# The self neighbour by chunk, and each output row of w1 once, in a fused window-graph and inverted-bottleneck kernel

## The diff under test

The self neighbour no longer goes through the gather. A third set of weights in `wVU` (the sum of the centre's and the neighbour's parts) is applied to `y` directly, once for every chunk of four pairs, as two jobs of the shared kind (`self_full`, `self_half`) with a GELU each, into a new tile `gself`; `maxima` takes the maximum of 8, and a new `join_self` on VectorE takes the maximum with `gself`, once a chunk. The `fc2` product waits for that join (`chunk_ready`).

w1 is computed once for each row: a strip computes 16 new rows, in parts of 8, and its first two rows are copied from the last two of the strip before, by GpSimd for the full groups (`keep`) and by two DMAs for the half group; the first strip of an image computes its row 0 in a part of its own and copies a row of zeros above it. The slots of w1's parts, of tap 0, of the second ReLU and of the taps, and the order of the taps of groups 2 to 4, are new.

```diff
-W1_AT = {-1: [(0, 0), (0, 1)], 0: [(0, 2), (1, 0)], 1: [(1, 1), (1, 2)], 2: [(2, 0), (2, 1), (2, 2)],
-         3: [(3, 0), (3, 1), (3, 2)], 4: [(4, 0), (4, 1)]}
-TAP0_AT = {4: [2], 5: [4]}
-TAP0_LATE = {0: [0], 1: [1], 4: [3]}
-RELU2_AT = {6: [0], 7: [1], 10: [2], 11: [3, 4]}
+W1_AT = {-1: [(0, 0), (0, 1), (0, 2)], 0: [(1, 0)], 1: [(1, 1), (1, 2)], 2: [(2, 0), (2, 1), (2, 2)],
+         3: [(3, 0), (3, 1), (3, 2)], 4: [(4, 0), (4, 2)]}
+KEEP_AT = {-2: (0, 1), 2: (2, 3)}
+UPPER_AT, LOWER_AT = {2: FULL}, {5: FULL}
+TAP0_AT = {}
+TAP0_LATE = {0: [0], 1: [1], 3: [2], 4: [3], 5: [4]}
+RELU2_AT = {6: [0], 7: [1], 9: [2], 10: [3], 11: [4]}
 W2_AT = {12: 0, 14: 1, 15: 2, 16: 3}
-TAP_COUNTS = [5, 4, 5, 5, 5, 5, 6, 5]
-ORDER = ('ssq', 'fc1', 'inv', 'fc2', 'w1', 'w2')
+TAP_COUNTS = [5, 5, 4, 5, 5, 6, 5, 5]
+SELF_AT = {2: 'self_half', 3: 'self_full', 4: 'self_half', 5: 'self_full'}
+ORDER = ('ssq', 'fc1', 'inv', 'self_full', 'self_half', 'fc2', 'w1', 'w2')
 ADD_AT = {o + 1: q for o, q in W2_AT.items() if q % 2 == 1}
 STORE_AT = {o + 2: q for o, q in W2_AT.items() if q % 2 == 1}
 FIRST = [(g, k) for k in range(1, TAPS) for g in (0, 1)]
-SECOND = [(g, k) for k in range(1, TAPS) for g in (2, 3, 4)]
+SECOND = [(2, 1), (3, 1), (2, 2), (3, 2), (4, 1), (2, 3), (3, 3), (4, 2), (2, 4), (4, 3), (3, 4), (2, 5), (4, 4), (3, 5),
+          (2, 6), (4, 5), (3, 6), (2, 7), (4, 6), (3, 7), (2, 8), (4, 7), (3, 8), (4, 8)]
...
+def w1_last(t, gr):
+
+    return (gr, 2 if t == 0 else 1 if gr < FULL else 0)
 
...
+    if p % SLOTS in SELF_AT and valid(b, B):
+        jobs.append((SELF_AT[p % SLOTS], b, p // PPC))
...
-        jobs += [("w1", t, s, part) for part in parts]
+        jobs += [("w1", t, s, part) for part in parts if part[1] < 2 or t == 0]
...
+                    for o, t, s, gr in due_in(UPPER_AT, b, p):
+                        if due(count := tap_number(s - 1, gr, TAPS - 1)):
+                            sp.wait_ge(tap_done, count)
+                        sp.sem_inc(sp_passed, 1)
+                        if t == 0:
+                            sp.dma_start(hpad[0:64, gr, 0, 1:W + 1], zrow[0:64, :]).then_inc(kept_half, 16)
+                        else:
+                            sp.dma_start(hpad[0:64, gr, 0:2, :], hpad[64:128, gr, 8:10, :]).then_inc(kept_half, 16)
+                    for o, t, s, gr in due_in(LOWER_AT, b, p):
+                        fb, fp = when(b, p, o - w1_slot(gr, 0))
+                        sp.wait_ge(misc_evac, job_at(fb, fp, "w1", (gr, 0)))
+                        sp.sem_inc(sp_passed, 1)
+                        sp.dma_start(hpad[64:128, gr, 0:2, :], hpad[0:64, gr, 8:10, :]).then_inc(kept_half, 16)
...
+            def keep(t, s, gr):
+
+                if due(count := tap_number(s - 1, gr, TAPS - 1)):
+                    pool.wait_ge(tap_done, count)
+                pool.sem_inc(pool_passed, 1)
+                if t == 0:
+                    nc.gpsimd.tensor_copy(hpad[:, gr, 0, 1:W + 1], zrow[:, :]).then_inc(kept, 1)
+                else:
+                    nc.gpsimd.tensor_copy(hpad[:, gr, 0:2, :], hpad[:, gr, STRIP:STRIP + 2, :]).then_inc(kept, 1)
...
+                elif kind == "self_full":
+                    bi, c = job[1:]
+                    last = nc.tensor.matmul(ps[:, :], wVU[:, 2, 0:ONE128], y[:, c, :], start=True, stop=True)
+                elif kind == "self_half":
+                    bi, c = job[1:]
+                    yc = y[:, c, :].rearrange("p (q win n) -> p q win n", q=PPC, win=2)
+                    for w in range(2):
+                        last = nc.tensor.matmul(ps[64 * w:64 * w + 64, 0:PPC * NODES].rearrange("p (q n) -> p q n", q=PPC),
+                                                wVU[:, 2, ONE128:O], yc[:, :, w, :], start=True, stop=True)
...
-                    top = STRIP * t - 1
-                    if gr < FULL:
-                        r0, r1 = 6 * m, 6 * m + 6
-                        lo, hi = max(top + r0, 0), min(top + r1, H)
-                        o = (lo - top - r0) * W
-                        last = nc.tensor.matmul(ps[:, o:o + (hi - lo) * W], w1T[:, gr * 128:(gr + 1) * 128],
+                    top = STRIP * t + 1
+                    if m == 2:
+                        n = 128 if gr < FULL else HALF
+                        last = nc.tensor.matmul(ps[0:n, 0:W], w1T[:, gr * 128:gr * 128 + n], x1[:, 0, :], start=True,
+                                                stop=True)
+                    elif gr < FULL:
+                        lo, hi = top + 8 * m, min(top + 8 * m + 8, H)
+                        last = nc.tensor.matmul(ps[:, 0:(hi - lo) * W], w1T[:, gr * 128:(gr + 1) * 128],
                                                 x1[:, lo:hi, :], start=True, stop=True)
                     else:
                         for u in range(2):
-                            first = top + 8 * u + 5 * m
-                            lo, hi = max(first, 0), min(first + 5, H)
-                            o = (lo - first) * W
-                            last = nc.tensor.matmul(ps[64 * u:64 * u + 64, o:o + (hi - lo) * W],
+                            lo, hi = top + 8 * u, min(top + 8 * u + 8, H)
+                            last = nc.tensor.matmul(ps[64 * u:64 * u + 64, 0:(hi - lo) * W],
                                                     w1T[:, FULL * 128:HID], x1[:, lo:hi, :], start=True, stop=True)
                 else:
                     t, s, q = job[1:]
...
-            def self_full(P, p):
-                r = p % 2
-                if due(count := P):
-                    pe.wait_ge(self_gelu, count)
-
-                pe.wait_ge(featT_evac, P + 3 if not isinstance(P, int) else min(P + 3, NPAIRS))
-                for w in range(2):
-                    nc.tensor.matmul(pself[:, 64 * w:64 * w + 64], VU[:, r, w, 0:ONE128], MV[:, r, w, KN * NODES:],
-                                     start=True, stop=True)
-
-            def self_half(P, p):
-                r = p % 2
-                for w in range(2):
-                    last = nc.tensor.matmul(pself[64 * w:64 * w + 64, 128:192], VU[:, r, w, ONE128:O],
-                                            MV[:, r, w, KN * NODES:], start=True, stop=True)
-                last.then_inc(self_ready, 1)
 
...
+                elif kind == "self_full" or kind == "self_half":
+                    bi, c = job[1:]
+                    if kind == "self_half":
+                        if due(count := CHUNKS * bi + c - 1):
+                            act.wait_ge(chunk_ready, count)
+                    if kind == "self_full":
+                        src = ps[:, :].rearrange("p (q win n) -> p q win n", q=PPC, win=2)
+                        dst = gself[:, c % 2, :, 0:2, :]
+                    else:
+                        src = ps[:, 0:PPC * NODES].rearrange("p (q n) -> p q n", q=PPC)
+                        dst = gself[:, c % 2, :, 2, :]
+                    nc.scalar.activation(dst, src, ACT.Gelu).then_inc(misc_evac, 1)
...
+                    if m == 2:
+                        h = 128 if gr < FULL else HALF
+                        nc.scalar.activation(hpad[0:h, gr, 1, 1:W + 1], ps[0:h, 0:W], ACT.Relu, bias=sh[0:h, :],
+                                             scale=sc[0:h, :]).then_inc(misc_evac, 1)
+                    elif gr < FULL or t < STRIPS - 1:
+                        if gr == FULL:
+                            act.wait_ge(kept_half, 32 * s + 16)
+                        elif m == 1:
+                            act.wait_ge(kept, FULL * s + gr + 1)
+                        r0 = 2 + 8 * m
+                        r1 = r0 + 8 - (m == 1 and t == STRIPS - 1)
+                        if m == 1 and t == STRIPS - 1:
                             nc.scalar.activation(hpad[:, gr, STRIP + 1, 1:W + 1], zrow[:, :], ACT.Copy)
-                        o = (r0 - 6 * m) * W
                         nc.scalar.activation(hpad[:, gr, r0:r1, 1:W + 1],
-                                             ps[:, o:o + (r1 - r0) * W].rearrange("p (row col) -> p row col", col=W),
+                                             ps[:, 0:(r1 - r0) * W].rearrange("p (row col) -> p row col", col=W),
                                              ACT.Relu, bias=sh, scale=sc).then_inc(misc_evac, 1)
...
-            def gelu_self(P, p):
-                act.wait_ge(self_ready, P + 1)
-                nc.scalar.activation(g[:, p % 2, :, :, KN],
-                                     pself[:, 0:192].rearrange("p (c n) -> p c n", c=3),
-                                     ACT.Gelu).then_inc(self_gelu, 1)
-
-            def tap0(b, p, o, t, gr):
-
-                m = 2 if gr < FULL else 1
-                fb, fp = when(b, p, o - w1_slot(gr, m))
-                act.wait_ge(misc_evac, job_at(fb, fp, "w1", (gr, m)))
+            def tap0(b, p, o, t, s, gr):
+                if gr < FULL:
+                    act.wait_ge(kept, FULL * s + gr + 1)
+                else:
+                    act.wait_ge(kept_half, 32 * s + 32)
+
```

(95 more changed lines are left out.)

## The computation

```python
# block 0, per 8x8 window of 64 nodes
y    = affine(conv1x1(x, fc1_w, fc1_b))             # 96 -> 96
idx  = 9 nearest nodes (self among them) by cosine distance
h    = gelu((concat[x_i, x_j - x_i] @ ew.T + eb) * es + et)   # 192 outputs per node and neighbour
h    = max over the 9 neighbours
x    = affine(conv1x1(h, fc2_w, fc2_b)) + x         # 192 -> 96
# block 1, per image
h    = relu(bn1(w1 @ x))                            # 96 -> 576
h    = relu(bn(depthwise 3x3(h, wd)))               # padding 1
x    = x + bn2(w2 @ h)                              # 576 -> 96
```

## The kernel as it stood

| | |
|---|---|
| time, median of 3 runs | 4308.5 us (4302.23 to 4312.94) |
| time of the profiled execution | 4302.27 us |
| span of the profiled execution | 4300.5 us |
| TensorE (PE) busy | 4078.2 us, 95% |
| VectorE (DVE) busy | 4077.2 us, 95% |
| ScalarE (ACT) busy | 3620.3 us, 84% |
| GpSimd (POOL) busy | 538.3 us, 13% |
| VectorE taps, 2560 | 2911.9 us busy |
| VectorE maxima, 512 | 992.9 us busy |
| chain that ended last | PE 61%, ACT 13%, issue 12%, DVE 12% |

### Its profile

One profiled execution on the slowest core, in us unless ns is written; L12 is line 12 of the kernel. 1 busy time (PEld: TensorE's weight loads), 2 busy tenths in 40 slices (PEclk: granted clock), 3 DMA queues, 4 the chain that ended last, 5 costly groups with the idle time before them and its releaser, 6 DMA issues.

```text
span 4300.5 us, 84159 instructions
## 1 busy us (share of the span) xinstructions
PE 4078.2 (95%) x26688; PEld 2423.2 (56%) x26688; DVE 4077.2 (95%) x5296; ACT 3620.3 (84%) x7141; POOL 538.3 (13%) x548
## 2 busy tenths in 40 slices
PE   5999999999999999999999999999999999999994
PEld 2555555555555555555555555555555555555552
DVE  2599999999999999999999999999999999999998
ACT  3888888888888888888888888888889888888873
POOL 0011111011111011111011111111111111110100
PEclk9999999999999999999999999999999999999997
DMA  1111121111111111120111111111111111211111
GB/s 48 23 31 33 25 45 18 33 38 30 35 31 31 27 38 32 26 44 16 36 36 24 43 27 32 29 33 34 29 40 20 37 33 25 45 18 25 31 21 24
DMA packets 52989, 134.11 MB, mean 31 GB/s; under 512 B 7778, under 2 KB 9058, under 8 KB 46372
## 3 DMA queue, kind: packets, MB, share of 16 engines
q0 software_dynamic: 28672, 50.35, 8.2%
q1 hardware_dynamic: 23876, 78.22, 6.8%
HBM read 77.68 MB, written 25.69 MB: 24 GB/s over the span
## 4 chain that ended last, share of the span: by engine, by line
PE 61%; ACT 13%; issue 12%; DVE 12%; DMA 0%; SPq 0%; DVEq 0%; ACTq 0%; POOL 0%; POOLq 0%
PE pg L572 15%; DVE acc L954 9%; PE pmisc L498 8%; PE pmisc L482 8%; PE pg L575 7%; PE pvu L559 7%; ACT MV L746 3%; PE pself L586 3%; ACT acc L779 2%; PE pmisc L450 2%; ACT g L763 2%; PE pmisc L500 2%; PE pvu L545 2%; PE pmisc L443 2%; PE pmisc L465 1%
## 5 line engine op out<-in xcount | busy, mean ns | idle before, releaser
L954 DVE SCALAR_TENSOR_TENSOR acc<-hpad,w,acc 128x1024 f32<-128x1024 f32 (+1 forms) x2560 | 2911.9, 1168 | 89.1 <-ACT acc L779 86.0
L572 PE MATMUL pg<-MV,VU 128*128 128x512 f32 x2048 | 1143.8, 640 | 15.6 <-ACT VU L754 14.8
L763 ACT ACTIVATE g<-pg 128x512 f32<-128x512 f32 x1536 | 916.0, 596 | 144.3 <-PE pg L575 75.7
L941 DVE TENSOR_REDUCE hid<-g 128x192 f32<-128x1728 f32 x512 | 992.9, 1939 | 0.0
L746 ACT ACTIVATE MV<-pvu,cst 64x512 f32<-64x512 f32 x1024 | 695.6, 679 | 12.4 <-PE pvu L545 0.2
L482 PE MATMUL pmisc<-x,w 96*128 96x384 f32 (+1 forms) x1536 | 571.6, 487 | 23.1 <-ACT hpad L693 18.5
L575 PE MATMUL pg<-MV,VU 128*64 128x512 f32 x2048 | 527.5, 592 | 0.0
L498 PE MATMUL pmisc<-acc,w 128*96 128x256 f32 x2048 | 494.8, 385 | 30.2 <-ACT acc L786 30.2
L693 ACT ACTIVATE hpad<-pmisc,sh,sc 128x384 f32<-128x384 f32 (+1 forms) x768 | 480.6, 661 | 20.1 <-DVE acc L954 12.7
L559 PE MATMUL pvu<-wVU,y 97*64 97x192 f32 x4096 | 446.6, 339 | 30.6 <-ACT MV L746 30.1
L498 PEld LDWEIGHTS pmisc<-acc,w 128*96 128x96 f32 x2048 | 331.2, 164 | 212.4 <-issue 108.6
(11 more groups left out here) (95 smaller groups left out, 4231.9 us busy)
## 6 DMA issues: line engine op xcount, KB each, us to landing
xin<-in_x_dram SPq DMA_DIRECT2D x32, 768.0 KB, 5.7
invb<-rows_dram SPq DMA_DIRECT2D x32, 768.0 KB
x<-in_x_dram POOLq DMA_DIRECT2D x128, 192.0 KB, 3.6
res<-x POOLq DMA_DIRECT2D x128, 192.0 KB, 3.5
out_dram<-res SPq DMA_DIRECT2D x128, 192.0 KB, 2.1
g<-in_consts_dram SPq DMA_DIRECT2D x1, 640.0 KB
w<-in_p_dram SPq DMA_DIRECT2D x1, 618.5 KB
rows_dram<-norm_rows SPq DMA_DIRECT2D x32, 16.0 KB, 1.4
```

Of the source, the lines that this page charges most:

```text
L572: last = nc.tensor.matmul(ps[:, :], VU[:, r, part, 0:ONE128], cols[part], start=True, stop=True)
L763: nc.scalar.activation(g[:, p % 2, part, :, 0:KN], pg[(3 * p + part) % 2][:, :].rearrange("p (n k) -> p n k", k=KN), ACT.Gelu).then_inc(ge ...
L941: nc.vector.tensor_reduce(hid[:, c % 2, j, :, :], g[:, r], op=ALU.max, axis=AX.X).then_inc(hid_ready, 1)
L954: nc.vector.scalar_tensor_tensor(out=dst, in0=src, scalar=wk, in1=dst, op0=ALU.mult, op1=ALU.add).then_inc(tap_done, 1)
```

## Timing with the edit

New time over old: 0.9979, so close to no change.

| | before | after |
|---|---|---|
| median | 4306.45 us (20 runs) | 4297.07 us (20 runs) |
| ratio | | 0.9979, 95% interval 0.9972 to 0.9985 |
| time of the profiled execution | 4302.27 us | 4299.05 us |
| span of the profiled execution | 4300.5 us | 4297.2 us |

What follows compares the result with a forecast made beforehand. TensorE and VectorE were taken to bound the kernel, then VectorE alone: 7.98 us plus 0.05 idle is 8.03 us a slot, 0.10 less in 512 slots, about 50 us, giving 4257 us (4222 to 4292).

Steps and rivals of the forecast that it cites:

- VectorE's work stays near 7.98 us a slot.: VectorE in steady slots: maximum 0.21 us less, join 0.23 and GpSimd copies 0.03 us a slot, staying near 7.98 us.
- VectorE would have 0.05 us of idle time left.: VectorE in steady slots: most of 0.19 us of idle, almost all waiting for tap 0, goes; 0.05 us remains.
- TensorE falls to 7.6 us a slot and becomes free.: TensorE in steady slots: busy 7.92 us, falls to about 7.6 us, leaving VectorE the only bound.
- the forecast's 0.33 us a slot: TensorE's predicted saving per steady slot: 0.18 us net from the self products and 0.15 us from w1.
- ScalarE falls from 7.06 to 6.6 us a slot, so tap 0 comes in time.: ScalarE in steady slots: self GELU 0.51 us becomes about 0.26, with fewer, larger evacuations; tap 0 should come in time.
- The stretch outside the steady slots is as before.: Start, end and tail: the forecast gave them no term, counting only 0.10 us less in 512 slots.
- The slot of the kernel before was 8.125 us.: Steady stretch of the kernel before: 520 us over 64 slots, taken as 8.125 us a slot.
- its case for a slower kernel: VectorE: copies stall it for their whole length, 0.17 us a slot, and the join drains its pipe; 8.17 us, 4330 us.
- The strongest way to the other side: VectorE: GpSimd copies stall it fully and the join drains its pipe; slot 8.17 us, kernel 4330 us; slower had chance 0.06.

## Looking back

### Why the prediction was wrong

The forecast was 50 us less, 4257 us (4222 to 4292), by 0.10 us a slot of 512; the kernel took 4297.07 us instead of 4306.45, within 0.3%, for which the forecast gave a chance of 0.12.

**The main cause of the small gain: the join on VectorE, with its drain.** The join reads what the maximum just ahead of it on the same engine writes, and "drain" stands for what that costs. VectorE was and is busy nearly all of the time. Per slot of 8.1 us the change takes 0.203 us off it by the maximum over eight in place of nine, but puts 0.219 us of join and 0.083 us of drain on it; against that stands the wait for ScalarE's tap 0, which fell by 0.154 us, from 0.191 to 0.037. With 0.017 us for slower small instructions and taps the sum is 0.04 us a slot. With the join left out, and the waits for it, the kernel took 4161.26 us in one run, 136 us less. With the same instructions in an order that puts a tap and a small instruction between the maximum and the join that reads it, it took 4258.10 us (ratio to before 0.9883, interval 0.9866 to 0.9899). Every one of the 77 joins between 1000 and 3500 us waited (us in total, times, longest):

```profile
DVE hid L975 <- DVE hid L966: 18.3, 77, 0.3
```

Step by step:

- *VectorE's work stays near 7.98 us a slot.* Right as a sum: from start to start and without idle time, 7.920 became 7.976 us. The terms were near: the shorter maximum 0.21 forecast and 0.203 measured with nothing behind it waiting, the join 0.23 and 0.219, the GpSimd copies 0.03, against 0.017 for all that the taps and small instructions lost.
- *The step that failed: VectorE would have 0.05 us of idle time left.* This counted the wait for tap 0 alone (0.037 us in fact) and gave the join no wait, though it reads what the instruction just ahead of it writes. That costs 0.060 us of idle a slot, and 0.023 us more because the maximum no longer overlaps its successor. The forecast named a drained pipe only in its case for a slower kernel, and put no price on it even there: its 8.17 us are 8.03 with the copies at 0.17 in place of 0.03. The drain is 43 us in 512 slots, and hiding it gave 39 us. Whether it is the emptying of VectorE's pipe or the time that the semaphore takes, no run separates.
- *TensorE falls to 7.6 us a slot and becomes free.* The direction was right, the size not: its busy time fell by 97 us, and the forecast's 0.33 us a slot is 169 us. Part of the difference is the clock. The mean granted clock fell from 0.992 to 0.981, and where TensorE had idled 2.24 us for the join the clock granted over 5 us was 0.68. By the clock's records TensorE was busy for 99 us at the lower level, 1.2 GHz, against 27 us before; with these halved its busy time fell by 133 us (an estimate). It mattered little, as TensorE isn't the bound any more: with nothing waiting for the join the kernel took 4286.24 us, some 11 us less.
- *ScalarE falls from 7.06 to 6.6 us a slot, so tap 0 comes in time.* ScalarE fell to 6.77 us. Tap 0 did come in time in the whole change, but the forecast's reason, ScalarE's load, doesn't bear it. The w1 half alone (each row of w1 once, fewer evacuations, new tables) left 0.158 us of idle of 0.191 and took 4306.07 us, no gain at all, with ScalarE busy for 439 of 520 us. The self half alone (self neighbour by chunk, maximum of eight, join), with ScalarE busy for 446 us, brought the idle time besides the join's to 0.046 us and took 4281.67 us, less than the whole change. Why w1's lighter load didn't make tap 0 early, although TensorE and ScalarE were both less busy than before, stays open.
- *The stretch outside the steady slots is as before.* It wasn't priced, and it lost. The tail is 8.0 us longer (154.8 us), because two GpSimd copies of 128 x 132 elements took 25.86 us beside back-to-back taps and VectorE then waited 7.14 us for what hangs on them; with those copies on ScalarE the tail was 147.2 us and the kernel took 4289.99 us. The first two and last two images and the start lost 3.7 us where the forecast's rate has 12 gained.
- *The slot of the kernel before was 8.125 us.* That divided 520 us by 64; from start to start over 384 slots it is 8.111 us, so 7 us of the forecast gain were never there.

By the traces some 45 us of the forecast gain are missing: 43 of drain, 7 of the old slot, 8 of the tail and some 9 in the first and last images and the start, less 21 us by which the forecast's other terms were together too dear (8.03 us against 8.072 less the drain). So it is partly luck that the kernel with the drain hidden took 4258.10 us, next to the forecast's 4257.

The strongest way to the other side that the forecast gave, copies that stall VectorE for their whole length, did not come: taps took 5.470 us a slot before and 5.473 after. It is mostly the copy that gives way. By the Trainium skill, "SBUF — State Buffer", section "Who interferes with whom", a VectorE instruction with two SBUF inputs contends with a GpSimd one that reads SBUF, and whoever comes first holds the shared ports. The trace agrees in part. A copy that began 0.24 us into a tap took 25.62 us and ended 0.16 us after the last tap of the run, while 24 more taps started. But two copies begun earlier in the same run were through in 2.74 us, and the two taps that started then lasted 1.34 and 1.31 us in place of 1.27.

### What to carry to other kernels

Where an engine is the bound, price a new instruction on it from start to start and with its dependence: put an independent instruction between a producer and its reader on the same engine, here worth 39 us for no change in work. A copy moved to GpSimd can be held up behind a run of VectorE instructions with two inputs: here one of 256 was, for 25.62 us, and it cost 7 us because other work waited for it. Look at the tail, where VectorE's maxima no longer break the run. And try the halves of a combined change apart: relief of two engines that aren't the bound is worth only the waits that it removes, and once one half had removed them the other half cost 15 us.

### What the runs showed of the hardware

- The join, which waits for the result of the maximum just ahead of it on VectorE, starts about 0.33 us later than an instruction that doesn't wait for it (1.98 against 1.65 us after the maximum's start): some 0.24 us of idle, and the lost overlap of some 0.08 us. The Trainium skill, "VectorE: DVE Perf Modes", section "The DRAIN you can't avoid", says of a chain of eight copies that a semaphore after each costs nothing extra. In this case a wait on the semaphore of the instruction just ahead does cost that, and the measurement decides.
- GpSimd copies can starve beside VectorE's two-input instructions. Two copies of 128 x 132 took 0.81 us beside a maximum, which has one input (lines below), and in the tail, between taps alone, once 2.74 and once 25.86 us:

```profile
2123.46 0.30 DVE L949 SCALAR_TENSOR_TENSOR feat<-idx,cst 128x16 f16<-128x16 uint32 x1
...
2123.68 1.74 DVE L966 TENSOR_REDUCE hid<-g 128x192 f32<-128x1536 f32 x1
...
2123.73 0.81 POOL L403 COPY hpad<-hpad 128x132 f32<-128x132 f32 x2
```

- The small feature instruction, with two inputs too, is longer beside GpSimd's copies, 0.30 us in the first of these lines. The 93 of the 512 that overlapped a copy of GpSimd took 0.275 us on the mean, the 419 others 0.167 us. The 70 taps of 128 x 1024 that overlapped a row copy took 1.216 us from start to start, 716 others 1.195 us.
